# Cross attention: outputs scaled instead of probabilities, and the q, k, v projections as three products of float32r parts

### What does this kernel compute?

```python
def _L1_xattn_ref(x, latents, mask, ...):          # x: context (32,128,128), latents: tokens (32,128,128)
    ...                                            # HEADS = 16, DIM_HEAD = 64, INNER = 1024
    xn = layernorm(x, ln_x_g, ln_x_b)
    ln = layernorm(latents, ln_l_g, ln_l_b)
    q = (ln @ Wq).reshape(b, m, h, d).transpose(0, 2, 1, 3)
    kv = jnp.concatenate([xn @ Wkv, ln @ Wkv], axis=1)
    kv = kv.reshape(b, n + m, 2, h, d)
    k = kv[:, :, 0].transpose(0, 2, 1, 3)
    v = kv[:, :, 1].transpose(0, 2, 1, 3)
    qn = rmsnorm(q, qn_g) * scale
    kn = rmsnorm(k, kn_g)
    sim = jnp.einsum('bhid,bhjd->bhij', qn, kn)
    ...                                            # masked keys get the lowest number
    attn = jax.nn.softmax(sim.astype(jnp.float32), axis=-1).astype(sim.dtype)
    out = jnp.einsum('bhij,bhjd->bhid', attn, v)
    out = out.transpose(0, 2, 1, 3).reshape(b, m, h * d)
    return out @ Wout + bout
```

### Which lines change?

The probabilities stay unscaled, and the attention output is divided by the row sum instead. For that GpSimd cuts the reciprocal row sums of a batch (128 queries x 16 heads) into three bf16 parts, TensorE transposes them, VectorE copies them out of PSUM, and TensorE spreads them over the 64 rows of each head with eight bf16 products by a constant matrix of zeros and ones, which adds the three parts again. The result lands in `tq_b`, the bank of the q and k transposes. ScalarE copies the raw outputs to SBUF as before, and VectorE multiplies the two. Second, the weights of q, k and v are cut once into two float32r parts, GpSimd cuts the normalized tokens of each batch into two, and each 128x512 product is a sum of three float32r products. The q and k buffer becomes a ring of 8 chunks instead of 12, the mask is picked by a column of the identity matrix out of a 32-row tile, and a few sub-steps of VectorE move.

```diff
@@ GpSimd
+            def split(i, b):
+                wait(pool, rd_s, i * 4 + 4)
+                wait(pool, rd3_p, i - 1)
+                wait(pool, rd3_s, i)
+                left = rden[:, b]
+                for n in range(3):
+                    part = rd3[:, b, NH1 * n:NH1 * n + NH1]
+                    wait(pool, part_s, i * 4 + 2 * n)
+                    cut = nc.gpsimd.tensor_copy(part, left)
+                    if n == 2:
+                        cut.then_inc(rd3_s, 1)
+                        break
+                    cut.then_inc(part_s, 1)
+                    wait(pool, part_s, i * 4 + 2 * n + 1)
+                    nc.gpsimd.tensor_tensor(rest[:, n], left, part, ALU.subtract).then_inc(part_s, 1)
+                    left = rest[:, n]
...
             def body(t, p):
+                if live(t - 5, NB):
+                    split(t - 5, (t - 5) % 2)
...
+                    if c == 5 and live(t - 1, NB):
+                        i, b = t - 1, (t - 1) % 2
+                        wait(pool, nT_s, i + 1)
+                        wait(pool, v_p, (i - 3) * 4)
+                        nc.gpsimd.tensor_copy(nTp[0][:, i % 4], nT[:, b]).then_inc(nTh_s, 1)
+                        wait(pool, nTh_s, i + 1)
+                        nc.gpsimd.tensor_tensor(nTp[1][:, i % 4], nT[:, b], nTp[0][:, i % 4].bitcast(F32), ALU.subtract
+                                                ).then_inc(nTp_s, 1)
...
-                i, b = t - 2, p
-                if live(i, NB):
-                    wait(pool, v_p, (i - 1) * 4)
-                    nc.gpsimd.tensor_copy(nT2[:, b], nT[:, b]).then_inc(nT2_s, 1)
@@ VectorE
+            for n in range(3):
+                c = slice(INNER * n, INNER * n + INNER)
+                dve.wait_ge(wh_s, n + 1)
+                nc.vector.tensor_tensor(w_p[1][:, c], K.w_raw[:, c], w_p[0][:, c].bitcast(F32), ALU.subtract).then_inc(w_s, 1)
...
                         wait(dve, ex, i4 * 8 + (s + 1))
+                        wait(dve, rd3_s, i4 - 1)
                         nc.vector.reciprocal(rden[:, b4, h0:h0 + 4], den[:, b4, h0:h0 + 4]).then_inc(rd_s, 1)
-                        wait(dve, rd_s, i4 * 4 + (s + 1) // 2)
-                        for h in range(h0, h0 + 4):
-                            last = nc.vector.tensor_scalar(prob[:, b4, h], prob[:, b4, h], rden[:, b4, h:h + 1], None,
-                                                           ALU.mult)
-                        last.then_inc(pn_s, 1)
...
+                    i, b, g = (t - 6, p, 1) if s == 2 else (i5, (p - 5) % 2, 0)
+                    if s in (2, 5) and live(i, NB):
+                        wait(dve, spread_p, i * 2 + g + 1)
+                        wait(dve, o_s, i * 2 + g + 1)
+                        wait(dve, y_p, i - 1)
+                        nc.vector.tensor_tensor(oT[:, b, 4 * g:4 * g + 4], tq_b[:].rearrange("p (c s) -> p c s", c=4),
+                                                o[:, b, 4 * g:4 * g + 4], ALU.mult).then_inc(oT_s, 1)
+                    if s == 3 and live(i5, NB):
+                        wait(dve, rd3_p, i5 + 1)
+                        wait(dve, spread_p, (i5 - 1) * 2)
+                        nc.vector.tensor_copy(rd3T[:, (p - 5) % 2], rd_ps).then_inc(rd3T_s, 1)
@@ ScalarE
+            for n in range(3):
+                c = slice(INNER * n, INNER * n + INNER)
+                nc.scalar.copy(w_p[0][:, c], K.w_raw[:, c]).then_inc(wh_s, 1)
+            act.wait_ge(w_s, 3)
...
-                        wait(act, tq_p, (i2 - 1) * NC)
-                        nc.scalar.copy(qk[:, b2, c], proj[c % 2][:]).then_inc(raw_s, 1)
+                        wait(act, tq_p, i2 * NC + c + 1 - RING)
+                        nc.scalar.copy(qk[:, (i2 * NC + c) % RING], proj[c % 2][:]).then_inc(raw_s, 1)
@@ TensorE
+            def product(dst, i, src, c0):
+
+                for k, (m, n) in enumerate(((0, 0), (0, 1), (1, 0))):
+                    last = nc.tensor.matmul(dst, nTp[m][:, i % 4, src], w_p[n][:, c0:c0 + 512],
+                                            start=(k == 0), stop=(k == 2))
+                return last
...
+            def spread(i, b, g, i3):
+
+                if g:
+                    wait(pe, tq_a, i3 * len(TQ_ACT) + 1 if live(i3, NB) else NB * len(TQ_ACT))
+                    wait(pe, oT_s, i * 2 + 1)
+                else:
+                    wait(pe, tq_d, i3 * len(TQ_DVE) + 2 if live(i3, NB) else NB * len(TQ_DVE))
+                    wait(pe, oT_s, i * 2)
+                    wait(pe, rd3T_s, i + 1)
+                for n in range(4):
+                    last = nc.tensor.matmul(tq_b[:, 128 * n:128 * n + 128], K.spread_of[:, 4 * g + n, :], rd3T[:, b],
+                                            start=True, stop=True)
+                last.then_inc(spread_p, 1)
...
-                        wait(pe, pn_s, i5 * 4 + (s // 2 + 1))
+                        wait(pe, ex, i5 * 8 + 2 * (s // 2) + 2)
...
-                                             onesr[:], mrow[:, i4, :].unsqueeze(1).to_broadcast([128, 2, S]),
+                                             K.identb[:, i4:i4 + 1].to_broadcast([128, S]),
+                                             mrow[:].unsqueeze(1).to_broadcast([128, 2, S]),
...
+                    if s == 2 and live(i6, NB):
+                        spread(i6, b6, 1, i3)
+                    if s == 5 and live(i5, NB):
+                        spread(i5, b5, 0, i3)
...
-                        src, w, c0 = QK[c]
-                        nc.tensor.matmul(proj[c % 2][:], nT[:, b2, src], w[:, c0:c0 + 512], start=True, stop=True
-                                         ).then_inc(qk_p, 1)
+                        src, c0 = QK[c]
+                        product(proj[c % 2][:], i2, src, c0).then_inc(qk_p, 1)
...
+                        if c == 2:
+                            wait(pe, oT_s, i6 * 2 + 2)
+                        if c == 4:
+                            wait(pe, oT_s, i5 * 2 + 1)
...
-                            nc.tensor.matmul(proj[n % 2][:], nT2[:, b4, src], K.wkv1[:, c0:c0 + 512],
-                                             start=True, stop=True).then_inc(v_p, 1)
+                            product(proj[n % 2][:], i4, src, c0).then_inc(v_p, 1)
+                    if s == 2 and live(i5, NB):
+                        wait(pe, rd3_s, i5 + 1)
+                        wait(pe, rd3T_s, i5)
+                        wait(pe, nT_s, min(t, NB))
+                        wait(pe, r_s, t - 6)
+                        nc.tensor.transpose(rd_ps, rd3[:, b5], K.identb[:]).then_inc(rd3_p, 1)
```

More of the change, by code:

```diff
@@ L109, in load_later @@
                  A["L1_xattn_" + w].rearrange("(p o) -> p o", o=1))
-    load(K.wx1_in, K.wq1[:], A["L1_xattn_Wq"])
-    load(K.wx1_in, K.wkv1[:], A["L1_xattn_Wkv"])
+    load(K.wx1_in, K.w_raw[:, 0:INNER], A["L1_xattn_Wq"])
+    load(K.wx1_in, K.w_raw[:, INNER:3 * INNER], A["L1_xattn_Wkv"])
     load(K.wx1_in, K.wout[:], A["L1_xattn_Wout"].rearrange("(c p) d -> p c d", p=128))
+    load(K.wx1_in, K.spread_of[:].rearrange("p c m -> p (c m)").bitcast(F32), A["c_spread_of"])
     load(K.wx1_in, K.bout[:], A["L1_xattn_bout"].partition_broadcast(128))
@@ L139, in load_stage @@
     K.qg = sb("qg_scaled", [128, 1])
-    K.wq1 = sb("wq1", [D, INNER])
-    K.wkv1 = sb("wkv1", [D, 2 * INNER])
+    K.w_raw = sb("w_raw", [D, 3 * INNER])
+    K.spread_of = sb("spread_of", [128, INNER // 128, 128], BF16)
     K.wout = sb("wout", [128, INNER // 128, D])
@@ L1130, in cross_attention @@
     NC = 6
-    QK = [(1, K.wq1, 0), (1, K.wq1, 512), (1, K.wkv1, 0), (1, K.wkv1, 512), (0, K.wkv1, 0), (0, K.wkv1, 512)]
-    V = [(1, INNER), (1, INNER + 512), (0, INNER), (0, INNER + 512)]
+    KV = INNER
+    QK = [(1, 0), (1, 512), (1, KV), (1, KV + 512), (0, KV), (0, KV + 512)]
+    V = [(1, KV + INNER), (1, KV + INNER + 512), (0, KV + INNER), (0, KV + INNER + 512)]
     QK_AT = {0: 0, 1: 1, 3: 2, 4: 3, 6: 4, 7: 5}
@@ L1160, in cross_attention @@
         nT = sb("nT", [D, 2, 2, S])
-        nT2 = sb("nT2", [D, 2, 2, S])
-        sq = sb("sq", [S, 2, 512])
+        nTp = [sb(f"nT_part{n}", [D, 4, 2, S], F32R) for n in range(2)]
+        w_p = [sb(f"w_part{n}", [D, 3 * INNER], F32R) for n in range(2)]
+        oT = K.w_raw[:, 0:2 * INNER].rearrange("p (b c s) -> p b c s", b=2, c=C)
+        sq = K.w_raw[:, 2 * INNER:3 * INNER].rearrange("p (b n) -> p b n", b=2)
         ss = sb("ss", [S, NC, 8])
@@ L1165, in cross_attention @@
         rs = sb("rs", [S, NC, 8])
-        qk = sb("qk", [S, 2, NC, 512])
+        RING = 8
+        qk = sb("qk", [S, RING, 512])
         v = sb("v", [S, 2, 2, INNER])
@@ L1174, in cross_attention @@
         probT = sb("probT", [S, 4, 4, S])
-        oT = sb("oT", [128, 2, C, S])
+        rd3 = sb("rden3", [S, 2, 128], BF16)
+        rest = sb("rden_rest", [S, 2, NH1])
+        rd3T = sb("rden3T", [128, 2, S], BF16)
+        o = sb("o", [128, 2, C, S])
         r = sb("r", [S, 2, D])
-        mask8 = sb("mask8", [1, NB, S], mybir.dt.uint8)
```

(72 more changed lines are left out.)

2 lines of the change are left out of this document (1 added, 1 removed).

### What did one profiled run look like?

How to read it: one execution, slowest core, us unless ns; L and a number is a source line. 1 busy time by engine, 2 the same in 40 slices (tenths; PEclk the granted TensorE clock), 3 DMA queues, 4 the chain that set the end, 5 groups by cost and what they waited for, 6 DMA issues and landing times. The chain is left out here.

```text
span 1969.7 us, 36662 instructions
## 1 busy us (share of the span) xinstructions
PE 1660.5 (84%) x12393; PEld 1177.8 (60%) x12393; DVE 1489.6 (76%) x3772; ACT 1037.5 (53%) x2728; POOL 828.7 (42%) x1209
## 2 busy tenths in 40 slices
PE   5999978499999957758999999999999999997444
PEld 3666657377777746634666666666666666665222
DVE  4777766745555569957888888888888888875898
ACT  4777751122222223336666766666666666663454
POOL 2444443100000025467555655655665555540234
PEclk9999986599999978978999999999999999999555
DMA  8100000000000000000000000000000000000000
GB/s 209 40 2 2 2 2 1 0 1 1 1 1 1 1 0 1 1 1 1 1 1 1 1 1 1 1 1 1 1 1 1 1 1 1 1 1 1 9 18 18
DMA packets 25898, 16.57 MB, mean 8 GB/s; under 512 B 4489, under 2 KB 25073, under 8 KB 25586
## 3 DMA queue, kind: packets, MB, share of 16 engines
q1 hardware_dynamic: 25714, 14.23, 2.7%
HBM read 12.13 MB, written 2.10 MB: 7 GB/s over the span
## 5 line engine op out<-in xcount | busy, mean ns | idle before, releaser
L1387 ACT ACTIVATE e_prob<-psum,e_neg_max 128x256 f32<-128x256 f32 x512 | 235.9, 473 | 287.7 <-DVE e_neg_max L1291 287.7
L1220 POOL TENSOR_TENSOR e_rs<-e_ssm,minus_half 128x8 f32<-128x8 f32 x192 | 320.8, 1671 | 16.0
L1291 DVE TENSOR_REDUCE e_neg_max<-psum 128x2 f32<-128x512 f32 x256 | 164.1, 683 | 33.4 <-PE psum L1473 33.4
L840 ACT ACTIVATE c_gate<-psum 128x512 f32<-128x512 f32 x112 | 67.0, 598 | 226.6 <-PE psum L850 226.6
L1274 DVE TENSOR_SCALAR e_prob<-e_prob,e_rden 128x256 f32<-128x256 f32 x512 | 167.9, 391 | 4.5
L1218 POOL TENSOR_SCALAR e_ssm<-e_ss 128x8 f32<-128x8 f32 x192 | 47.4, 247 | 290.3 <-DVE e_ss L1280 290.3
L1456 PE MATMUL psum<-ident,e_prob 128*128 128x128 f32 x1024 | 156.7, 276 | 11.9 <-ACT e_probT L1394 5.8
L1504 PEld LDWEIGHTS psum<-ident,e_qk 128*128 128x128 f32 x768 | 96.2, 142 | 116.3 <-issue 89.2
L1280 DVE TENSOR_REDUCE e_ss<-e_sq 128x8 f32<-128x512 f32 x192 | 129.6, 676 | 46.0 <-ACT e_sq L1368 42.0
L1456 PEld LDWEIGHTS psum<-ident,e_prob 128*128 128x128 f32 x1024 | 116.0, 141 | 66.2 <-issue 44.6
L371 ACT ACTIVATE a_prob<-psum,a_neg_max 128x128 f32<-128x128 f32 x512 | 142.1, 430 | 12.4 <-DVE a_neg_max L307 12.4
(11 more groups left out here) (262 smaller groups left out, 4023.5 us busy)
## 6 DMA issues: line engine op xcount, KB each, us to landing
ctx_tok<-in_ctx SPq DMA_DIRECT2D x4, 512.0 KB, 8.1
out_dram<-f_xo SPq DMA_DIRECT2D x32, 64.0 KB, 1.5
x_tok<-in_x SPq DMA_DIRECT2D x4, 448.0 KB, 6.6
wkv<-in_L_xattn_Wkv SPq DMA_DIRECT2D x1, 1024.0 KB, 6.5
expert_of<-in_c_expert_of SPq DMA_DIRECT2D x1, 704.0 KB, 6.1
wg<-in_L_ffn_w_gate SPq DMA_DIRECT2D x1, 704.0 KB, 5.8
wu<-in_L_ffn_w_up SPq DMA_DIRECT2D x1, 704.0 KB, 6.9
wd<-in_L_ffn_w_down SPq DMA_DIRECT2D x1, 704.0 KB, 6.8
```

What stands on the lines that cost most here:

```text
L1220: nc.gpsimd.tensor_tensor(rs[:, c], ssm[:, c], K.half[:, 0:8], ALU.pow).then_inc(rs_s, 1)
L1291: nc.vector.tensor_reduce(neg_max[:, b4, h0:h0 + 3:2], score[odd][:].rearrange("q (h k) -> q h k", h=2), AX, ALU.max, negate=True).then_in ...
L1387: last = nc.scalar.activation(prob[:, b4, h], score[odd][:, 256 * n:256 * n + 256], ACT.Exp, bias=neg_max[:, b4, h:h + 1], accum_out=den[: ...
```

### How long did it take before?

| what | value |
|---|---|
| median of 3 runs | 1970.04 us (1967.24 to 1973.97) |
| the profiled execution, own time | 1971.47 us |
| its span in the trace | 1969.7 us |
| TensorE busy, share of the span | 1660.5 us, 84% |
| VectorE busy | 1489.6 us, 76% |
| ScalarE busy | 1037.5 us, 53% |
| GpSimd busy | 828.7 us, 42% |
| mean granted TensorE clock | 0.917 of full speed |

### What did the forecast say?

TensorE was taken as the limit. Projections 1.2, plus 0.7 wait, plus a little, less 0.9 spreading: 1.2 us a batch, 40 to 45 us over 32 batches, against about 5 us cutting weights; forecast 1931 us, range 1898 to 1966.

### Faster or slower?

New time over old: 1.006, so slower.

The changed kernel took 1981.41 us (median of 6 runs, 1980.52 to 1988.74) against 1969.97 us before: a ratio of 1.006 with a 95% interval of 1.0043 to 1.0077, so slower by 11 us. Its profiled execution took 1980.85 us with a span of 1978.9 us.

The account below looks back on a forecast made before the run.

Parts of the forecast that it names:

- the first: In the steady cross attention TensorE sets the pace: busy 383.7 of 400 us, a batch taking 28.6 us.
- the two multiplies: VectorE's two added 128x512 multiplies from PSUM, about 0.75 each; VectorE was to stay well under TensorE.
- the 5.4 us a batch of scaling: VectorE's scaling of probabilities, the largest piece removed, 75.0 us in the stretch, said to lie beside the limiting engine.
- three float32r products: In the projections on TensorE, three cost 0.87 to 0.96 us against 1.03; ten save 0.7 to 1.6 us a batch.
- the wait of the probability transposes for the scaled tile: TensorE's direct gain from dropping the scaling: 9.6 us, or 0.7 us a batch.
- Cutting the weights: Splitting the weights at the start of the stage was to cost about 5 us.
- The way to the other side that was named: Spreading shares the transposes' bank; TensorE waits twice, about 2 us a batch, time near 1990 us; chance of slower 0.10.

### Why was the prediction wrong?

The forecast was 1931 us, 2% faster; the kernel came out at 1981 us, 0.6% slower. A step below is the time from one batch to the next in the steady cross attention. It is cut into eight sub-steps, 0 to 7, and a round is the stretch of two of them in which VectorE takes the row maxima of four heads and ScalarE their exponentials.

- **The step that failed was the first: that TensorE sets the pace, because it was busy for 384 of 400 us.** It does not. In three of the four rounds of a step of the changed kernel its scores were ready 0.3 to 1.6 us before VectorE took their maxima (0.9 to 1.3 us in the kernel before). With the q, k and v products put back to float32 in the changed kernel, TensorE was busy for 28.38 instead of 26.90 us a step, and the step stayed at 29.20 us. With the projections in three parts and the probabilities scaled as before, where the forecast's logic gives about 1930 us, the kernel took 1991.6 us. The Trainium skill, page Perfetto Trace Analysis, section Identifying the Most-Contended Engine, says that the busy share of matmuls is not a good measure of how close a kernel is to roofline, its peak rate. No run here measures that distance; but at 92.1% and 97.2% busy the step was one and the same, so the share did not tell whether TensorE set the pace either.

- **What sets the step is a ring of VectorE and ScalarE.** Row maxima on VectorE release exponentials on ScalarE; behind these ScalarE's list has copies and squares; VectorE's list has the sum of those squares ahead of its next maxima. In 400 us of the changed kernel's steady state the exponentials waited for the maxima in all 55 rounds, 128.1 us in all. Four such rounds make the step of 28.83 us before and 29.20 us after; TensorE takes part in one of them, from sub-step 6 to 0, where its scores wait for a ScalarE copy, and that one is 7.51 to 7.53 us in every kernel.

- **The main cause of the loss: the change took most of VectorE's work out of places where VectorE waited anyway, and put work into places where the ring runs through VectorE.** The account of a step is -0.96 us in the round from 2 to 4, +0.73 from 0 to 2, +0.59 from 4 to 6: +0.37 us, and 25 steady steps make 9.2 of the 11.4 us by which the median rose. The forecast had set the two multiplies at nothing because VectorE stays well under TensorE, and had no term for the residual add and its statistics, which the change moves. The two losses were each shown alone. With the residual add and its statistics (0.74 us of VectorE) moved from sub-step 1 to behind the maxima of sub-step 2, the round from 0 to 2 fell from 7.85 to 7.13 us and the kernel to 1965.7 us. With the output multiply of sub-step 5 cut from 0.68 to 0.18 us, the step fell by 0.51 us and the time to 1970.2 us.

- **Where the saved scaling went.** The forecast held that the 5.4 us a batch of scaling lie beside the limiting engine. Most of it was worth nothing indeed, but for another reason: VectorE's busy time fell from 25.0 to 20.9 us a step, and its wait for ScalarE's squares rose from 1.26 to 5.53 us (75.7 x 29.20 / 400). In the kernel before, with the scaling narrowed so that each of the four groups of a step was 0.5 us shorter, one of the four showed in the step (28.83 to 28.30 us): the one in the round from 2 to 4, the only round in which VectorE had not waited for squares.

- **Terms whose size was right but which don't count:** three float32r products take 0.90 us against 1.03 for one in float32; the wait of the probability transposes for the scaled tile went. Both only let TensorE idle. Cutting the weights, set at 5 us, took 4.6 us; but from the first instruction of the stage to the first transpose it is 7.2 us after and 6.8 us before, since the kernel before spent 4.2 us there clearing and filling a mask row that the change made short.

- **The way to the other side that was named, 2 us a batch of waits for the bank shared by spreading and transposes, had the sign by luck.** TensorE waits 0.4 us a step ahead of the spreading (5.3 us in 13.7 steps), and has room for it. What the multiply costs, it costs as a place in VectorE's list.

What stays open: the two repairs were not run together, and whether TensorE would set the step once the ring is much shorter was not tried. In the round from 2 to 4 it is near: the scores are ready only 0.3 us before the maxima take them.

### What carries over to other kernels?

In a software pipeline where each engine goes through its list in order, neither the busiest engine nor the sum of saved work tells the gain. Find the instruction that repeats once a round, follow back what released it over one whole step, and ask of each piece that moves whether it stands between a wait and the next release or ahead of the wait. A wait that ends on the same engine every round (here 17.5 us in 400 of VectorE waiting for squares) marks the place ahead of which savings vanish and behind which every added instruction counts in full. That holds as long as some of the wait is left: with the scalings put back behind a layer-norm scaling that had come to stand there, VectorE came after the squares in the round from 0 to 2, and that round grew to 7.98 us.

### What did the runs show of the hardware?

- Less work on TensorE made the kernel slower. With two of three float32r products left out it took 2006.4 us instead of 1981.4. In 18 of its 25 steady steps the granted clock fell for a while, and they took 29.96 to 30.45 us; the seven that kept the full clock took 29.17 or 29.18 us. In one of the 18, TensorE was busy for 0.56 us in a stretch of 1.83 us, the granted clock then went from 1.00 (2.4 GHz) to 0.50 (1.2 GHz), and eight score products took 1.96 us instead of 1.13. The Trainium skill, page TensorE: Matmul & The Clock Gate, section HAM oscillation, tells of a matmul kernel in which the waits between groups of matmuls bring the slow clock back in every group; the trace agrees, in 18 of 25 steps.
- Four VectorE scalings of 128x256 took 1.14 us while GpSimd rested and 1.83 to 1.93 us while GpSimd worked on SBUF tiles (128x512 in the kernel before, 128x256 with the tokens cut in parts). In each long group one scaling of the four is the long one, 0.9 to 1.1 us against some 0.35; it lies over a GpSimd instruction of 0.7 to 1.15 us and ends within 0.2 us of its end. Narrowed to 8 of 256 columns, that one still took 1.02 us, its neighbours 0.23. So its length was about that of GpSimd's instruction and hardly depended on its own size. That GpSimd holds it up was read from the traces and not isolated. The Trainium skill, page GPSIMD Engine Reference, section 1. Specifications, says that GpSimd shares its SBUF interfaces with VectorE and names the VectorE instructions that contend; the trace agrees in so far as the long groups are those beside GpSimd work; whether this scaling runs in such a mode no run shows.
